# Two-layer decoder: weighing the values of 8-dimension heads by two key tiles at a time instead of one

## The edit

In "cross" a group's tiles are weighed at steps 7 (tiles 0 to 2), 11, 15, 19 and 23 (two each), and the last two at step 3 of the next group; before, one tile at each of the 13 odd steps. In the short attentions both tiles of a group are weighed at step 1 of the next group; before, one at step 3 and one at step 1 of the next. The copy of the sum moves with the last weighing, from step 1 to step 3 in "cross". The work itself is the same.

```diff
+    OUT_AT = 3 if cross else 1
...
+                def weigh_before(b, g, par):
+
+                    if g:
+                        for kt in range(KT - 2, KT):
+                            weigh(b, b * 4 + g - 1, g - 1, par, kt)
+                    elif b:
+                        for kt in range(KT - 2, KT):
+                            weigh(b - 1, b * 4 - 1, 3, 1 - par, kt)
+
...
                             scoresT(b, b * 4 + g, g, par, s)
-                            if s % 2 and s > 1:
-                                weigh(b, b * 4 + g, g, par, s // 2 - 1)
-                            elif s % 2 and g:
-                                weigh(b, b * 4 + g - 1, g - 1, par, KT - 1)
-                            elif s % 2 and b:
-                                weigh(b - 1, b * 4 - 1, 3, 1 - par, KT - 1)
+                            if s == OUT_AT:
+                                weigh_before(b, g, par)
+                            elif s % 4 == 3 and cross:
+                                for kt in range(s // 2 - 2 if s > 7 else 0, s // 2):
+                                    weigh(b, b * 4 + g, g, par, kt)
...
-                weigh(NB - 1, NB * 4 - 1, 3, 1, KT - 1)
+                weigh_before(NB, 0, NB % 2)
...
-                            if s == 1 and not (b == 0 and g == 0):
+                            if s == OUT_AT and not (b == 0 and g == 0):
                                 copy_out(b, b * 4 + g, g)
```

## The program it belongs to

```python
def _L1_xattn_ref(queries, keys, values, attention_mask, Wq, bq, Wk, bk, Wv, bv):
    q = (queries @ Wq.T + bq).reshape(b_s, nq, HEAD, D_HEAD)
    k = (keys @ Wk.T + bk).reshape(b_s, nk, HEAD, D_HEAD)
    v = (values @ Wv.T + bv).reshape(b_s, nk, HEAD, D_HEAD)
    att = jnp.einsum('bqhd,bkhd->bhqk', q, k) / np.sqrt(D_HEAD).astype(jnp.float32)
    att = jax.nn.softmax(att, axis=-1)
    out = jnp.einsum('bhqk,bkhd->bqhd', att, v)
    return out.reshape(b_s, nq, D_MODEL)
...
x = _layernorm(x + _L0_attn_ref(...))    # 8-dimension heads, rotary, 256 keys
x = _layernorm(x + _L0_xattn_ref(...))   # 64-dimension heads, 1601 keys
x = _layernorm(x + _L0_ffn_ref(...))
x = _layernorm(x + _L1_attn_ref(...))    # 8-dimension heads, 256 keys
x = _layernorm(x + _L1_xattn_ref(...))   # 8-dimension heads, 1601 keys
x = _layernorm(x + _L1_ffn_ref(...))     # 8 experts
```

## Where the time went without the edit

| | |
|---|---|
| time before, median of 3 runs | 884.83 us (882.85 to 885.82) |
| profiled execution | 885.08 us; span of its slowest core 883.3 us |
| busy over the span | PE 84%, DVE 73%, ACT 54%, POOL 46% |
| last attention (weighings 633.0 to 816.3 us) | the largest stage the change touches |
| of it 720 to 800 us, busy | PE 75.44 us, DVE 67.19 us, ACT 56.98 us, granted clock 1.00 |
| of it 620 to 720 us, busy | PE 92.80 us, DVE 80.71 us, ACT 64.57 us, granted clock 0.92 |
| 540 to 580 us (second short attention), busy | PE 34.63 us, DVE 31.46 us, ACT 22.62 us, granted clock 0.83 |
| exponentials of one step, 128x512 | 597 ns mean |
| maxima of one unit, 128x400 | 568 ns mean |

### Its profile

One profiled execution on the slowest core, in us unless ns is written; L12 is line 12 of the kernel. 1 busy time (PEld: TensorE's weight loads), 2 busy tenths in 40 slices (PEclk: granted clock), 3 DMA queues, 4 the chain that ended last, 5 costly groups with the idle time before them and its releaser, 6 DMA issues. The chain is left out here.

```text
span 883.3 us, 16055 instructions; the slowest of 8 cores (878.7 to 883.3 us)
## 1 busy us (share of the span) xinstructions
PE 744.2 (84%) x5660; PEld 362.0 (41%) x5660; DVE 643.2 (73%) x1349; ACT 479.8 (54%) x902; POOL 410.3 (46%) x353
## 2 busy tenths in 40 slices
PE   2677885888889999999889956895899999999795
PEld 1434331444444555655545643441233333332342
DVE  2666867788888888788786847886887888881334
ACT  1244671345556666566544401690277777677694
POOL 4712340566666666666667724643022226300363
PEclk9989996899999999999999976896699999999798
DMA  6010003000000000000000000100010002100000
GB/s 179 13 40 6 30 1 110 1 20 20 20 20 19 20 20 20 20 20 19 20 20 20 14 10 28 25 2 12 1 34 29 28 28 63 34 1 1 1 1 12
DMA packets 20077, 21.69 MB, mean 25 GB/s; under 512 B 5108, under 2 KB 14070, under 8 KB 19998
## 3 DMA queue, kind: packets, MB, share of 16 engines
q1 hardware_dynamic: 17360, 18.21, 7.7%
q10 hardware_dynamic: 2638, 2.46, 1.0%
HBM read 12.27 MB, written 0.26 MB: 14 GB/s over the span
## 5 line engine op out<-in xcount | busy, mean ns | idle before, releaser
L1548 POOL TENSOR_TENSOR wide_acc<-wide_acc,exps 128x512 f32<-128x512 f32 (+1 forms) x164 | 209.0, 1274 | 88.6 <-ACT exps L1499 75.5
L1025 ACT ACTIVATE exps<-banks 128x512 f32<-128x512 f32 (+1 forms) x272 | 154.7, 603 | 109.8 <-PE banks L937 107.5
L1499 ACT ACTIVATE exps<-banks 128x512 f32<-128x512 f32 (+1 forms) x208 | 122.3, 597 | 117.9 <-PE banks L1397 109.6
L1580 DVE TENSOR_REDUCE wide_mpart<-banks 128x1 f32<-128x400 f32 (+1 forms) x256 | 138.2, 572 | 47.4 <-PE banks L1375 36.2
L1114 DVE TENSOR_REDUCE cross_mpart<-banks 128x1 f32<-128x400 f32 (+1 forms) x256 | 132.2, 568 | 32.1 <-PE banks L914 28.5
L1409 PE MATMUL banks<-exps,values 128*64 128x256 f32 (+1 forms) x832 | 111.9, 393 | 0.0
L1375 PE MATMUL banks<-keys,wide_Q 128*128 128x400 f16 (+1 forms) x256 | 85.1, 356 | 31.2 <-DVE wide_mpart L1580 22.9
L1396 PE MATMUL banks<-wide_Q,keys 128*128 128x256 f16 (+1 forms) x416 | 103.0, 275 | 0.7 <-DVEq L1599 0.7
L1397 PE MATMUL banks<-wide_Q,wide_whole 128*128 128x256 f16 (+1 forms) x416 | 102.8, 275 | 0.0
L914 PE MATMUL banks<-keys,queries_apart 128*128 128x400 f16 (+1 forms) x256 | 84.7, 365 | 13.1 <-PEq L867 9.0
L300 ACT ACTIVATE keys<-banks 64x512 f16<-64x512 f32 (+1 forms) x128 | 64.0, 500 | 46.9 <-PE banks L272 45.7
(11 more groups left out here) (231 smaller groups left out, 1134.2 us busy)
## 6 DMA issues: line engine op xcount, KB each, us to landing
wide_whole<-keys SPq DMA_DIRECT2D x32, 200.1 KB, 3.1
moe_whole<-in_moe_w SPq DMA_DIRECT2D x16, 256.0 KB, 3.0
wide_whole<-in_ctx ACTq DMA_DIRECT2D x1, 768.0 KB
wide_whole<-in_ctx SPq DMA_DIRECT2D x1, 768.0 KB
wide_whole<-in_wide_wk ACTq DMA_DIRECT2D x1, 512.0 KB, 5.9
wide_whole<-in_wide_wv ACTq DMA_DIRECT2D x1, 512.0 KB, 8.0
queries_apart<-room SPq DMA_DIRECT2D x32, 16.0 KB, 1.8
room<-in_wide_wq SPq DMA_DIRECT2D x1, 512.0 KB, 3.4
```

Source lines behind the costliest of these rows:

```text
L1025: nc.scalar.activation(P[0:kn[kt], (g * STEPS + s) % 8].rearrange("p j q -> p (j q)"), psB[0:kn[kt], s % 2], ACT.Exp, scale=SCALE).then_in ...
L1499: nc.scalar.activation(P[0:kn[t], (p * KT + t) % 8].rearrange("k i q -> k (i q)"), psB[0:kn[t], (p * KT + t) % 2], ACT.Exp, scale=SCALE).t ...
L1548: nc.gpsimd.tensor_tensor(out[0:kn[t]], out[0:kn[t]], exps_of(p, t)[0:kn[t]], ALU.add).then_inc(p_summed, 1)
L1580: nc.vector.tensor_reduce(mpart[:, t, 1 - i, part:part + 1], k.ps[:, SCORE_BANKS[ch % AB], 0:cuts[part + 1] - cuts[part]], AX.X, ALU.max). ...
```

## Measured

New time over old: 1.0152, so slower.

| | before | after |
|---|---|---|
| median, us | 885.19 (882.85 to 885.82) | 898.38 (897.2 to 898.8) |
| profiled execution, span of the slowest core, us | 883.3 | 895.3 |
| ratio after to before | | 1.0152 (95%: 1.0131 to 1.0173) |

The change makes the kernel 1.5% slower, 13 us by the medians. Where some executions of a kernel fell into a slower state of the chip with a lower granted clock, its median further down is that of its other, fast executions.

A forecast was written before the change was run, and what follows sets the result against it. TensorE and VectorE were taken to limit the last attention in turns. Gains of 6 us (seven "cross" groups) and 2 us (short attentions), less 3 us (last group) and 1 us (tails), gave 4 us less: 880.8 us, range 872 to 890.

The forecast's parts named there:

- the sum's first term: Seven "cross" groups of the last attention, where TensorE is the limit: about 6 us gained.
- What a merged tile saves: TensorE: a tile appended to a weighing costs about 0.43 us, not 0.67 us, so each merged tile saves about 0.24 us.
- That little of it reaches the end: Whole kernel: little of TensorE's 17 us saving shows; VectorE waited for plain scores only 20.5 us in 175.
- The rival of the prediction: Two banks of turned scores bind in all groups: 8 us lost, short attentions' 2 us kept, 891 us; slower had chance 0.3.
- The last group: Last group of the last attention, without plain scores: ScalarE waits more for turned scores, 2 to 3 us lost.
- The short attentions: The short attentions: 16 merges save 4 us of TensorE, of which 2 us gained reach the end.
- Appended weighings at the tails: Each attention's end: the appended weighing costs 0.4 us more, about 1 us lost in all.

## Looking back

### Why the prediction was wrong

The forecast was 880.8 us, 4 us faster, in a range up to 890 us; the kernel took 898.38 us against 885.19 us. The step that failed is the sum's first term: 6 us gained in seven of the eight groups of the last attention. They lost 5.6 us, on the average of the cores and against the same weighings made singly but one tile later.

**The main cause.** TensorE's order is fixed, and the next turned scores (those from which ScalarE takes the exponentials) stand behind the whole run of weighings (the values times the exponentials). With two weighings in one run they start 1.49 us behind the last ones, and not 1.06 us as with one weighing; ScalarE uses up its two banks and idles, 0.90 us at a typical place. Then the chain turned scores, exponentials, free bank, turned scores paces TensorE, and the time that the merging saved, and more, is waited for. Where nothing else limits, in the last group, the round of four exponentials went from 2.46 to 2.89 us and ScalarE's idle time in it from 0.22 to 0.73 us. With the merging in the last attention alone the kernel lost 9.7 us; with the same weighings made later but singly it lost 0.7 us (ratio 1.0009, up to 1.0019); with exponentials of half the columns the loss from merging shrank to 2.6 us, and with the maxima halved as well it turned into a gain of 2.2 us. By the Trainium skill (TensorE: Matmul & The Clock Gate, The mechanism) matmuls start and end in program order. The traces agree: the turned scores at 773.69 us began behind the weighings of 772.51 us, although ScalarE had worked off its banks at 773.21 us.

The granted clock adds a little: on the slowest core it stood at 0.50 for 10.2 us around the start of the last group and not for 3.4 us. Cores that spent equal time at 0.50 in the last attention took about 7 us longer after the change, where all cores on the average took 7.9 us longer.

**What a merged tile saves: right.** The estimate was 0.43 us for an appended tile and not 0.67 us. In the kernel after, turned scores with two weighings behind them hold TensorE 1.31 us (772.20 to 773.51) against 0.88 us with one. The Trainium skill (TensorEngine Tiling (Array Packing), Key Properties) states that a change of the tiling mode drains TensorE. The traces agree in kind: a weighing in four column groups starts 0.31 us behind turned scores, where a matmul of the full array starts 0.21 us behind them.

**That little of it reaches the end: the sign was wrong.** The prediction put seven groups of the last attention down as 6 us gained. It reckoned the two-bank chain as binding there only now and then, because VectorE, close to the limit itself, would hide it. That argument failed. VectorE doesn't hide the chain: the plain scores that it reduces to maxima stand in the same queue behind the weighings and behind turned scores that wait, so VectorE was kept waiting 28.9 us in 175 us and not 20.5 us. Both partners lose. Between the merged weighings and the single ones made later, the seven groups differ by 5.6 us (209.1 and 203.5 us on the average of the cores).

**The rival of the prediction: near in size, in part by luck.** It let the chain bind in all groups, 0.15 us for each of 52 pairs of tiles, 8 us lost in the last attention, with 2 us gained in the short ones: 891 us. The last attention did lose about that, 7.9 us in the traces of the whole change and 8.3 us between the merged and the later single weighings. But the loss isn't 0.15 us a pair: it is 0.09 us in the three groups behind the first copy (1.76 us over 19.5 pairs) and 0.43 us in the last group. Of its arithmetic the first steps held (turned scores 1.5 us behind the last ones, exponentials at 1.9 us; the trace has 1.49 and 1.91 us), but it put the fourth step at 3.05 us against 2.90 us for two tiles, and the trace has 3.54 us at this place (772.20 to 775.74), where VectorE's maxima hold the plain scores up as well. The 2.90 us were those of one fast place too: the groups between the first and the seventh copy took 3.1 to 3.9 us for two tiles before the change. Most of what the rival lacked up to 898.38 us is the short attentions, which lost time instead of gaining 2 us.

**The last group: right in size.** 2 to 3 us lost were forecast. Its steady round lost 0.43 us; over the six rounds of a group that is 2.6 us, and the group took 2.7 us more than with the later single weighings on the average of the cores, 2.2 us on cores where the granted clock was 1.00 throughout it (17.03 and 14.82 us).

**The short attentions: wrong sign.** They were put down as 2 us gained. The whole change took about 4 us more than the change in the last attention alone (898.38 and 893.99 us). On the average of the cores the first attention loses 3.3 us from its first weighing on, and the second 0.5 us from its first copy to its last. At one place in the first attention, where a tile was appended, the distance from these turned scores to the next grew from 1.54 us (124.41 to 125.95) to 1.97 us (125.85 to 127.82), the 0.43 us of the appended tile; eight of them make 3.4 us, an estimate. The weighing that was taken out at step 3 gave nothing back where TensorE was waiting anyway. The end of the first attention, before the change:

```profile
127.77 0.64 PE L950 MATMUL banks<-exps,room 128*32 128x256 f32 x8
...
129.01 0.20 PEld L961 LDWEIGHTS banks<-identity,rope_oT 128*128 128x128 f32 x2 [1.08 <-issue]
129.04 0.41 PE L961 MATMUL banks<-identity,rope_oT 128*128 128x128 f32 x2 [0.63 <-DVEq L325]
```

The same place after the change, where that weighing has moved to step 1:

```profile
126.16 1.07 PE L951 MATMUL banks<-exps,room 128*32 128x256 f32 x16
...
129.33 0.38 PE L938 MATMUL banks<-queries_apart,room 128*128 128x512 f16 x1
...
130.91 0.41 PE L962 MATMUL banks<-identity,rope_oT 128*128 128x128 f32 x2 [1.20 <-DVEq L325]
```

TensorE's idle time ahead of the transposition grows from 0.63 to 1.20 us: taking the weighing out there gave nothing, since the wait for VectorE ended it, 1.58 us behind the turned scores in both kernels (127.46 to 129.04 and 129.33 to 130.91). That the other groups of the first attention behave like this one was not read place by place. In the second attention as many tiles were appended and only 0.5 us lost, so there most of their time must have come back at step 3, but where is not shown. Appended weighings at the tails were counted, 0.4 us each; in the first attention the last two copies lie 4.73 us apart before (125.58 to 130.31) and 5.18 us after (127.30 to 132.48), 0.45 us more.

**What stays open.** How the remaining 2.6 us with half exponentials divide between VectorE, the granted clock (0.50 for 30.7 us of the last attention with single weighings and for 32.9 us with merged ones) and the 0.41 us from turned scores to exponentials was not separated. A third bank for turned scores, which would cut the chain, wasn't tried, and neither were shorter maxima with full exponentials.

### What to carry to other kernels

Merging work in TensorE's fixed order saves its transitions only if the partners' buffers cover the longer run: here two banks of 0.6 us of work each had to bridge 1.49 us plus 0.41 us to the first result, and a saving of 0.24 us a merge became a loss. Before merging, write down the longest gap between two feeds of each partner, and compare it with what its buffers hold. A piece that stands in a stretch where the engine waits is free, and moving it into a full stretch costs its whole length: at the end of the first attention taking a weighing out gave nothing, and appending it elsewhere cost 0.43 us. And compare stages over all cores: the slowest cores gave 2.2 and 9.4 us for two stages that lost 4.3 and 7.9 us on the average.

### What the runs showed that was not expected

- With the exponentials cut from 0.6 to under 0.4 us the kernel before gained only 3.4 us (880.9 us), and the chain still bound after the merging. The 0.41 us from the start of turned scores to the start of their exponentials is nearly all the matmul's own time, 0.38 us in the rows, and doesn't shrink with ScalarE's work. By the Trainium skill (TensorE: Matmul & The Clock Gate, Single matmul latency) a single bf16 matmul of 512 columns takes (398 + 512) / 2.4 = 379 ns at the upper clock, and the trace agrees for these f16 ones with its 0.38 us.
- Halving the maxima as well took 12 us off the single weighings (880.9 to 869.1 us), but 7.9 us of it lie ahead of the first copy of the last attention (61.6 and 53.7 us from the end of the second attention, average of the cores). There the first exponentials wait for the first group's maxima, ScalarE's longest wait falling from 30.3 to 24.7 us, and the granted clock stood at 0.50 for 14.5 us and not for 28.2 us. In the six groups between the first and the seventh copy the kernel gained 4.0 us (138.3 and 134.3 us), and the second and third of these groups gained nothing (49.2 and 49.1 us). So VectorE, 81% to 84% busy there in the kernel before (80.71 us of 100, 67.19 us of 80), was the limit in some groups and not in others.
